# Cross attention of a four-layer Perceiver: the weighted sums of groups 0 to 3 issued in one place instead of two

## The chip, the cores and the metric

The kernel runs on one core of one Trainium2 chip, as one program of 102,356 profiled instructions. The metric is the device time of that core in microseconds (us). Its engines work through their own instruction streams at the same time and wait for each other by semaphores: TensorE (PE in the profile, PEld for its weight loads), VectorE (DVE), ScalarE (ACT), GpSimd (POOL) and the DMA queues.

## The reference, cut to what matters

The model has four layers; each has a cross attention from 64 latent rows per batch element to 1601 context rows, then a self attention and a feed-forward block, each added to `x`. There are 16 batch elements, 256 channels and 16 heads of 16 channels. The change is in the cross attention alone. Layer 1's is:

```python
x = x + _L1_xattn_ref(_layernorm(x), ctx_1024, ctx_1024, Wq, bq, Wk, bk, Wv, bv, Wo, bo)
q = split_heads(x @ Wq + bq); k = split_heads(ctx @ Wk + bk); v = split_heads(ctx @ Wv + bv)
p = softmax(einsum('bhqd,bhkd->bhqk', q, k) / sqrt(16))     # 64 x 1601 per head
out = einsum('bhqk,bhkd->bhqd', p, v) -> (64, 256) @ Wo + bo
```

Layer 0 adds a float mask to the scores, layer 2 replaces the scores of masked keys, and layers 1 and 3 have no mask.

## The kernel before, in words

`cross_attention` is written once and called for the four layers. It works in 32 halves `u` (`HALVES`): a half is one batch element and eight of its 16 heads, packed as four rows of 128 partitions (`ROWS`). A half has seven steps `i` (`STEPS`), since 1601 keys are 13 blocks of 128, two blocks to a step; a step's two blocks are called a group here, groups 0 to 6. There is no scheduler: `steps()` lists halves and steps, each engine's function walks that list, and the order in which an engine's code calls its pieces is the order in which it executes them.

What PE issues in a step, in this order:

- in steps 0 to 3 the scores of the next half, `scores(u + 1, i)` (line L474): twelve matmuls on 32-row tiles into banks 0 to 3 of PSUM. The first matmul into each bank waits until DVE's `largest` (L641 or L644) has taken the bank's scores of the step before out to `prob`.
- `turn(u, i)` (L486): eight transposes of the exponentials of group `i` into banks 4 and 5 (`TURNED`). Before them PE waits until the copy of the group before has emptied these banks.
- in steps 0, 2, 4 and 6 `make_keys(u + 2, i // 2)` (L502): a quarter of the keys of the half after next; in steps 1, 3 and 5 `make_values` (L516): two blocks of the next batch element's values. Both write bank 7 (`UNIT`), one after the other, and each waits until the one before has been taken out of it.
- `weighted(u, x)` (L531) for the groups that the table `WEIGHTED_AT` lists for the step: the exponentials of group `x`, transposed, times the values, on tiles of 32 output rows, summed in bank 6. It waits until the transposed group has been copied to `prob_t`, a ring of four slots. Groups 4 to 6 come in step 0 of the half after, with `spread_denominators` (L541) behind them.

Transposed groups 0 to 3 are copied to `prob_t` by ACT and groups 4 to 6 by DVE (`turned_copy`, L599). Of the keys, ACT takes the high part of quarters 0 and 1 (L743), DVE that of quarters 2 and 3 (L663), and DVE the low part of all (L671); the low part is the last reader of bank 7. In layer 2 one DVE instruction (L660) takes the keys out, and POOL splits them later. DVE's order in step 4 is: reciprocals of the denominators (L678), copy of group 4, high part of keys quarter 2, low part of it. ACT also takes the exponentials of the next half (L737) in steps 4 to 6.

In the last two halves no keys or values are made any more, and the layer's output projection (L563) is threaded in between.

Of the kernel before, what the change touches and what calls it, by code (L numbers as in the profile page):

```python
# [298 lines left out]
CH = len(KCH)  # L299
TURNED, HEADS, UNIT = 4, 6, 7  # L300
LAST = HALVES - 1
WEIGHTED_AT = {2: (0, 1), 4: (2, 3)}

def cross_attention(k, L, scale, mask=None, wo='Wo', bo='bo'):

# [148 lines left out]
    def pe():  # L454
# [65 lines left out]
        def weighted(u, i):  # L520
            b, g = u // 2, u % 2
            if i == 0:
                pe.wait_ge(*values_out(b, 4))
                pe.wait_ge(*values_out(b, 6))
                if u:
                    pe.wait_ge(*st.at('both', u))
            pe.wait_ge(*turned_out(u, i))
            for a, x in enumerate(blocks(i)):
                w = rows_of(x)
                for r in range(ROWS):  # L530
                    mm = pe.matmul(ps[32 * r:32 * r + 32, HEADS, g * P:(g + 1) * P],  # L531
                                   vals[b % 2][0:w, x, (ROWS * g + r) * 32:(ROWS * g + r + 1) * 32],
                                   prob_t[0:w, ring(u, i), a, r * P:(r + 1) * P], start=(x == 0), stop=(x == KT - 1))
            mm.then_inc(st['pv_mm'], 1)
# [33 lines left out]
        for u, i, attend, score, chunk, pairs in steps():  # L568
# [15 lines left out]
            if attend:  # L584
                for x in WEIGHTED_AT.get(i, ()):
                    weighted(u, x)
# [1813 lines left out]
```

## Time and profile before

| | before |
|---|---|
| time, median of 3 runs | 4147.26 us (4145.27 to 4153.11) |
| profiled execution: its time, its span | 4159.4 us, 4158.1 us |
| mean granted clock of TensorE | 0.950 |
| busy share of the span | PE 92%, PEld 77%, DVE 67%, ACT 52%, POOL 38% |

The profiled execution took 0.3% longer than the median of the timed runs; the trace is of that execution. A busy share is the mean over stages with different limits. The rows of a timeline begin with the start of a merged run of equal instructions, in us from the span's start, and its length. Runs on PE overlap a little at their ends, since matmuls are pipelined and their ends are modelled, so the distance from one start to the next is the time that a run costs.

### The profile page before, as it was taken

How to read it: one execution, taken by the hardware profiler on the slowest of the kernel's cores; microseconds unless marked ns; L12 is line 12 of the kernel's file. 1: busy time of each engine (PE TensorE's matmuls, PEld its weight loads, DVE VectorE, ACT ScalarE, POOL GpSimd, SP SyncE). 2: the span in 40 equal slices, each digit the busy share in tenths (PEclk: the TensorE clock that was granted, in tenths of full speed). 3: DMA queues.
4: the chain of work that ended last, by engine and by line, in shares of the span. 5: the costliest groups of instructions: out<-in, count | busy, mean ns of one | idle time of the engine just before them, and what ended most of it. 6: DMA issues, size and time to landing. Idle time of an engine off the chain costs nothing. (4 is left out here: it accounts for less than half of the span.)

```text
span 4158.1 us, 102356 instructions
## 1 busy us (share of the span) xinstructions
PE 3807.4 (92%) x42928; PEld 3192.4 (77%) x42928; DVE 2786.9 (67%) x7213; ACT 2149.2 (52%) x2975; POOL 1596.7 (38%) x1645
## 2 busy tenths in 40 slices
PE   7999999865999999988999999986997999999866
PEld 6888888634888888757788888865986888888656
DVE  5777777665777777753777777755446777777544
ACT  4555555453655555533445454533654555555434
POOL 3444343201322333220666655503773333322146
PEclk9999999987999999988999999986998999999978
DMA  3122123001111111000211111102542111110035
GB/s 95 49 65 57 49 65 109 17 23 39 42 37 37 41 37 33 19 30 34 66 53 53 49 64 50 33 12 94 187 147 74 37 33 41 41 33 26 13 108 173
DMA packets 125594, 235.94 MB, mean 57 GB/s; under 512 B 9920, under 2 KB 114768, under 8 KB 121296
## 3 DMA queue, kind: packets, MB, share of 16 engines
q1 hardware_dynamic: 118032, 175.58, 14.2%
q0 software_dynamic: 7104, 53.81, 3.7%
q8 instruction: 341, 5.59, 0.6%
q14 instruction: 117, 0.96, 0.1%
HBM read 208.39 MB, written 20.97 MB: 55 GB/s over the span
## 5 line engine op out<-in xcount | busy, mean ns | idle before, releaser
L599 ACT COPY prob_t<-ps 128x1024 f32<-128x1024 f32 x512 | 517.9, 1012 | 1162.8 <-PE ps L486 1162.8
L486 PE MATMUL ps<-c_ident,prob 128*128 128x128 f32 (+1 forms) x6656 | 916.4, 279 | 12.7 <-ACT prob L737 10.0
L486 PEld LDWEIGHTS ps<-c_ident,prob 128*128 128x128 f32 (+1 forms) x6656 | 717.8, 141 | 189.2 <-issue 157.6
L737 ACT ACTIVATE prob<-prob,nmx 128x1601 f32<-128x1601 f32 x512 | 828.6, 1625 | 1.2 <-DVE nmx L650 1.1
L502 PE MATMUL ps<-ctx,wk 128*128 128x400 f32 (+1 forms) x3072 | 691.5, 361 | 24.0 <-DVE vals L609 13.9
L516 PE MATMUL ps<-wv,ctx 128*128 128x256 f32 x4992 | 704.7, 289 | 3.6 <-DVE vals L609 3.1
L516 PEld LDWEIGHTS ps<-wv,ctx 128*128 128x128 f32 x4992 | 620.0, 186 | 10.8 <-DVE vals L609 4.0
L641 DVE CUSTOM_DVE_ANT_0 prob<-ps,mk 128x400 f32<-128x400 f32 (+2 forms) x1024 | 526.2, 569 | 113.1 <-PE ps L474 110.5
L644 DVE TENSOR_SCALAR_CACHE_REDUCE prob<-ps 128x400 f32<-128x400 f32 (+2 forms) x1024 | 526.1, 570 | 91.4 <-PE ps L474 91.0
L502 PEld LDWEIGHTS ps<-ctx,wk 128*128 128x128 f32 x3072 | 535.0, 191 | 47.5 <-DVE vals L609 28.3
L599 DVE COPY prob_t<-ps 128x1024 f32<-128x1024 f32 (+1 forms) x384 | 402.2, 1047 | 238.8 <-PE ps L486 238.5
L810 POOL CAST ctx<-raw_ctx 128x804 fp32r<-128x804 f32 x240 | 205.1, 855 | 736.9 <-PE ps L502 736.9
L474 PE MATMUL ps<-keys,q_parts 32*128 32x400 f32 (+1 forms) x6144 | 474.7, 379 | 5.2
L531 PE MATMUL ps<-prob_t,vals 128*32 128x128 f32 x13312 | 444.5, 275 | 1.2 <-DVE prob_t L599 1.2
L531 PEld LDWEIGHTS ps<-prob_t,vals 128*32 128x32 f32 x13312 | 339.8, 110 | 102.1 <-issue 99.2
L812 POOL TENSOR_TENSOR ctx<-raw_ctx,ctx 128x804 fp32r<-128x804 f32 x240 | 402.8, 1678 | 19.3
L852 POOL TENSOR_TENSOR diag<-c_ident,rden 128x128 f32<-128x128 f32 x512 | 188.7, 400 | 501.7 <-DVE rden L678 501.7
L474 PEld LDWEIGHTS ps<-keys,q_parts 32*128 32x128 f32 x6144 | 274.7, 184 | 137.5 <-issue 70.1
L671 DVE SCALAR_TENSOR_TENSOR keys<-ps,cols,keys 128x400 fp32r<-128x400 f32 (+2 forms) x384 | 243.4, 634 | 130.3 <-ACT keys L743 123.1
L2132 POOL TENSOR_TENSOR parts<-raw,parts 128x1368 fp32r<-128x1368 f32 (+2 forms) x70 | 205.4, 2943 | 65.7 <-ACT parts L2045 65.1
L609 ACT COPY vals<-ps 128x512 f32<-128x512 f32 x256 | 149.3, 583 | 129.0 <-PE ps L516 129.0
L2007 PE MATMUL ps<-x_parts,parts 128*114 128x256 f32 (+1 forms) x1440 | 189.1, 289 | 13.9 <-DVE x_parts L2205 7.6
(350 smaller groups left out, 4298.4 us busy)
## 6 DMA issues: line engine op xcount, KB each, us to landing
raw_ctx<-in_ctx_t SPq DMA_DIRECT2D x120, 400.0 KB, 3.3
raw_ctx<-in_ctx_t SPq DMA_DIRECT2D x60, 402.0 KB, 5.2
raw_ctx<-in_ctx_t SPq DMA_DIRECT2D x60, 399.0 KB, 3.2
mk<-in_mask_f SPq DMA_DIRECT2D x32, 400.2 KB, 5.4
mk<-in_mask_i SPq DMA_DIRECT2D x16, 800.5 KB, 4.4
sorted<-zeros SPq DMA_DIRECT2D x2, 3840.0 KB, 20.6
rows<-sorted SPq DMA_DIRECT2D x30, 256.0 KB, 4.9
done<-done SPq DMA_DIRECT2D x30, 256.0 KB, 2.3
```

The costliest lines, as they stand in the source:

```text
L474: mm = pe.matmul(ps[:, r, 0:kw], q_parts[b % 2][rows, qp, g, :], keys[g][rows, kp, k0:k0 + kw], start=(m == 0), stop=(m == 2))
L486: mm = pe.transpose(ps[0:w, turn_bank(u, i) + a, r * P:(r + 1) * P], prob[u % 2][:, r, x * P:x * P + w], cst['ident'][:])
L502: mm = pe.matmul(ps[:, to, 0:kw], wk[:, wp, c, g * P:(g + 1) * P], ctx[:, xp, c, k0:k0 + kw], start=(c == 0 and m == 0), stop=(c == C - 1 ...
L516: mm = pe.matmul(ps[0:w, to, a * D:(a + 1) * D], ctx[:, xp, c, x * P:x * P + w], wv[:, wp, c, :], start=(c == 0 and m == 0), stop=(c == C ...
L531: mm = pe.matmul(ps[32 * r:32 * r + 32, HEADS, g * P:(g + 1) * P], vals[b % 2][0:w, x, (ROWS * g + r) * 32:(ROWS * g + r + 1) * 32], prob_ ...
L599: copy(prob_t[0:w, ring(u, i), 0:nb, :], ps[0:w, turn_bank(u, i):turn_bank(u, i) + nb, :]).then_inc(st[sem], 1)
L641: v.tensor_tensor_reduce(o, ps[:, r, 0:vw], mk[b % 2][:, k0:k0 + vw], 1.0, NEG, ALU.add, ALU.max, mx[:, r, i:i + 1]).then_inc(st['s_out'], 1)
L644: v.tensor_scalar(o, ps[:, r, 0:vw], 0.0, NEG, ALU.add, ALU.max, accum_out=mx[:, r, i:i + 1]).then_inc(st['s_out'], 1)
L671: v.scalar_tensor_tensor(keys[g][:, 1, k0:k0 + vw], ps[:, key_bank(h, i), 0:vw], k.col(name + 'bk')[:, g:g + 1], keys[g][:, 0, k0:k0 + vw] ...
L737: a.activation(prob[h % 2][:, r, :], prob[h % 2][:, r, :], ACT.Exp, bias=nmx[:, r:r + 1], accum_out=den[h % 2][:, r:r + 1]).then_inc(st['e ...
L812: p.tensor_tensor(ctx[:, 1, :, columns(i)], raw, ctx[:, 0, :, columns(i)].bitcast(F32), ALU.subtract).then_inc(st['ctx_lo'], 1)
L2132: p.tensor_tensor(parts[j % 2][:, 1, w0:w1], raw[j % 2][:, w0:w1], parts[j % 2][:, 0, w0:w1].bitcast(F32), ALU.subtract).then_inc(st['w_lo ...
```

## The change

The table that tells PE in which step it issues the weighted sums of groups 0 to 3 has one entry instead of two. The four groups now come as the last work of step 3. Nothing else in the program differs, and the instruction streams of DVE, ACT, POOL and the DMA queues stay as they are.

```diff
-WEIGHTED_AT = {2: (0, 1), 4: (2, 3)}
+WEIGHTED_AT = {3: (0, 1, 2, 3)}
```

The table is read at the end of each step of PE's stream:

```python
            if attend:
                for x in WEIGHTED_AT.get(i, ()):
                    weighted(u, x)
```

PE's stream from the scores of step 2 to the end of step 4, in the first half of layer 0, before (a matmul with fp32 operands stands once here and twice in the trace, so `x16` here is `x32` there; transposes, keys, values and scores have the same counts in both):

```order
L474 MATMUL ps<-keys_7,q_parts_17 128x400 x12
L486 MATMUL ps<-c_ident,prob_13 128x128 x8
L502 MATMUL ps<-ctx,wk 128x400 x6
L531 MATMUL ps<-prob_t,vals_11 32x128 x16
L474 MATMUL ps<-keys_7,q_parts_17 128x400 x12
L486 MATMUL ps<-c_ident,prob_13 128x128 x8
L516 MATMUL ps<-wv,ctx 128x256 x12
L486 MATMUL ps<-c_ident,prob_13 128x128 x8
L502 MATMUL ps<-ctx,wk 128x400 x6
L531 MATMUL ps<-prob_t,vals_11 32x128 x16
L486 MATMUL ps<-c_ident,prob_13 128x128 x8
L516 MATMUL ps<-wv,ctx 128x256 x12
```

The same place in the changed program:

```order
L474 MATMUL ps<-keys_7,q_parts_17 128x400 x12
L486 MATMUL ps<-c_ident,prob_13 128x128 x8
L502 MATMUL ps<-ctx,wk 128x400 x6
L474 MATMUL ps<-keys_7,q_parts_17 128x400 x12
L486 MATMUL ps<-c_ident,prob_13 128x128 x8
L516 MATMUL ps<-wv,ctx 128x256 x12
L531 MATMUL ps<-prob_t,vals_11 32x128 x32
L486 MATMUL ps<-c_ident,prob_13 128x128 x8
L502 MATMUL ps<-ctx,wk 128x400 x6
L486 MATMUL ps<-c_ident,prob_13 128x128 x8
L516 MATMUL ps<-wv,ctx 128x256 x12
```

The 16 weighted sums that stood between the keys of step 2 and the scores of step 3, and the 16 that stood between the keys of step 4 and the transposes of step 5, now stand together between the values of step 3 and the transposes of step 4. The keys of step 2 are followed at once by the scores of step 3, and the keys of step 4 at once by the transposes of step 5.

DVE's stream in the same half, from the end of step 3 on, which is the same in both programs: largest score, reciprocals, copy of group 4, high and low part of keys quarter 2, copy of group 5.

```order
L650 TENSOR_REDUCE nmx<-mx 128x4
L678 RECIPROCAL rden<-den_21 128x4
L599 COPY prob_t<-ps 128x1024
L663 TENSOR_SCALAR keys_6<-ps,cols 128x400
L671 SCALAR_TENSOR_TENSOR keys_6<-ps,cols,keys_6 128x400
L599 COPY prob_t<-ps 128x1024
```

On DVE nothing moved.

## Rows read from the trace of the kernel before

**Rows 1.** Windows, layers 0, 1: PE, PEld, DVE, ACT, POOL busy us (instructions), clock, DMA

```profile
59.40:776.50 717.10, 705.21 (x8649) 601.32 (x8650) 539.92 (x1496) 409.44 (x528) 277.53 (x288) 0.99 0.23 62
1049.40:1767.30 717.90, 705.76 (x8649) 601.86 (x8650) 540.11 (x1496) 409.34 (x528) 213.88 (x273) 1.00 0.13 35
```

**Rows 2.** Waits of PE over the span: total us, times, longest

```profile
PE ps L486 <- DVE prob_t L599: 1.8, 4, 0.5
```

**Rows 3.** Timeline of PE, layer 0, half 7: start us, length us, work

```profile
223.87 1.33 PE L474 MATMUL ps<-keys,q_parts 32*128 32x400 f32 x12
...
225.98 1.35 PE L502 MATMUL ps<-ctx,wk 128*128 128x400 f32 x6
227.25 1.08 PE L531 MATMUL ps<-prob_t,vals 128*32 128x128 f32 x32
228.27 0.82 PE L474 MATMUL ps<-keys,q_parts 32*128 32x400 f32 x12
229.02 1.09 PE L486 MATMUL ps<-c_ident,prob 128*128 128x128 f32 x8
229.87 1.66 PE L516 MATMUL ps<-wv,ctx 128*128 128x256 f32 x12
231.36 1.03 PE L486 MATMUL ps<-c_ident,prob 128*128 128x128 f32 x8
232.19 1.36 PE L502 MATMUL ps<-ctx,wk 128*128 128x400 f32 x6
233.48 1.08 PE L531 MATMUL ps<-prob_t,vals 128*32 128x128 f32 x32
234.49 1.09 PE L486 MATMUL ps<-c_ident,prob 128*128 128x128 f32 x8
235.34 1.67 PE L516 MATMUL ps<-wv,ctx 128*128 128x256 f32 x12
236.90 0.65 PE L486 MATMUL ps<-c_ident,prob 128*65 128x128 f32 x4
```

**Rows 4.** Timeline of DVE, same half

```profile
226.72 0.57 DVE L641 CUSTOM_DVE_ANT_0 prob<-ps,mk 128x400 f32<-128x400 f32 x1
...
227.99 0.63 DVE L671 SCALAR_TENSOR_TENSOR keys<-ps,cols,keys 128x400 fp32r<-128x400 f32 x1 [0.69 <-ACT keys L743]
...
232.43 1.22 DVE L599 COPY prob_t<-ps 128x1024 f32<-128x1024 f32 x1 [0.94 <-PE ps L486]
233.59 0.64 DVE L663 TENSOR_SCALAR keys<-ps,cols 128x400 fp32r<-128x400 f32 x1
234.26 0.63 DVE L671 SCALAR_TENSOR_TENSOR keys<-ps,cols,keys 128x400 fp32r<-128x400 f32 x1
235.62 1.22 DVE L599 COPY prob_t<-ps 128x1024 f32<-128x1024 f32 x1 [0.73 <-PE ps L486]
```

**Rows 5.** Timeline of ACT, same half: copy of transposed group 3

```profile
230.15 1.02 ACT L599 COPY prob_t<-ps 128x1024 f32<-128x1024 f32 x1 [2.19 <-PE ps L486]
```

**Rows 6.** Page, part 5: the weighted sums' weight loads

```profile
L531 PEld LDWEIGHTS ps<-prob_t,vals 128*32 128x32 f32 x13312 | 339.8, 110 | 102.1 <-issue 99.2
```

**Rows 7.** Timeline of PE, layer 0: values followed by scores

```profile
200.08 1.67 PE L516 MATMUL ps<-wv,ctx 128*128 128x256 f32 x12
201.68 0.82 PE L474 MATMUL ps<-keys,q_parts 32*128 32x400 f32 x12
```

**Rows 8.** Timeline of PE and DVE, layer 2, a half's steps 2 to 5

```profile
2344.55 1.34 PE L502 MATMUL ps<-ctx,wk 128*128 128x400 f32 x6
...
2353.92 1.66 PE L516 MATMUL ps<-wv,ctx 128*128 128x256 f32 x12
...
2352.17 0.63 DVE L660 SCALAR_TENSOR_TENSOR kf<-ps,cols,kept 128x400 f32<-128x400 f32 x1
```

**Rows 9.** Timeline of PE, layer 0: keys followed by scores

```profile
238.09 1.27 PE L502 MATMUL ps<-ctx,wk 128*128 128x400 f32 x6
239.29 0.83 PE L474 MATMUL ps<-keys,q_parts 32*128 32x402 f32 x12
```

## The prediction

> **What bounds the kernel now.** I read the windows of the cross attentions first. From the first to the last transpose of layer 0, PE is busy for 705.21 of 717.10 us, at a granted clock of 0.99, and layer 1 has the same numbers within a microsecond [rows 1]; DVE has 540 us of work there and ACT 409. So PE's stream sets the time, and the change only permutes this stream. The waits of PE say that nothing near the change is late today: over the whole span the transposes (L486) waited four times for a copy of `prob_t` by DVE, 1.8 us in all [rows 2]. That list hides one kind of wait, one that falls inside a run: in half 7 scores and transposes of step 2 take 2.11 us (223.87 to 225.98), those of step 3, the same work, 1.60 (228.27 to 229.87) [rows 3]. The 0.51 between them is scores waiting for banks while the run is under way.
>
> Then I read one half row by row on PE and on DVE [rows 3, 4]. What the reader is to see: the two weighted runs of 1.01 to 1.02 us (227.25 to 228.27, and 233.48 to 234.49) stand exactly where a bank is being emptied. The second one covers DVE. The transposes of step 4 start at 231.36; DVE begins to copy them at 232.43, then takes the high and the low part of the keys of step 4, until 234.26 + 0.63 = 234.89. PE's transposes of step 5 (234.49) need the first of these three, since they write the banks that the copy empties, and the values of step 5 (235.34) need the third, since they write bank 7. Both find them done with 0.84 us (234.49 less 232.43 + 1.22) and 0.45 us to spare. That margin is smaller than the weighted run that gives it.
>
> A release costs about 0.06 us: the transposes of step 6 start at 236.90, 1.56 after the values before them, where those of step 4 came 1.49 after theirs; the copy they need ends at 235.62 + 1.22 = 236.84 [rows 3, 4]. So they waited some 0.07, and 0.06 lies between end and start.
>
> **The change, part by part.** I count from the start of the keys of step 2 to the start of the values of step 5. Before: 235.34 - 225.98 = 9.36 us [rows 3].
>
> 1. Keys of step 2, now followed by scores: 1.27, as now (225.98 to 227.25) [rows 3].
> 2. Scores of step 3: 0.75 and a wait. They would start at 227.25; DVE's last of four passes over the scores of step 2 ends at 226.72 + 0.57 = 227.29, and 0.06 for the release is 227.35 [rows 4]. The fourth bank is 0.1 late: 0.85. Bounds: 0.75 (the other three banks' work hides it), and 0.75 + 0.51 = 1.26, what they cost in step 2 [rows 3].
> 3. Transposes of step 3: 0.85 (229.02 to 229.87).
> 4. Values of step 3: bank 7 must be free of the keys of step 2, whose low part ends at 227.99 + 0.63 = 228.62 [rows 4]; the values now come at 225.98 + 1.27 + 0.85 + 0.85 = 228.95, so it is. They cost 1.49 before transposes (229.87 to 231.36), but 1.60 before a run on narrow tiles (200.08 to 201.68) [rows 7]. Weighted sums are on narrow tiles too: I take 1.60, bounds 1.49 and 1.60.
> 5. All 64 weighted records at once. A run of 32 costs 1.01; its weight loads take 110 ns each, four tiles side by side [rows 6], which is 8 x 0.11 = 0.88, and 0.13 is left for its edges. Together they are 16 x 0.11 + 0.13 = 1.89. Bounds: 2 x 1.01 = 2.02 and 16 x 0.11 = 1.76. They need group 3 in `prob_t`: ACT's copy starts 230.15 - 229.02 = 1.13 after the transposes and takes 1.02 [rows 5], while 0.85 + 1.60 = 2.45 lie between. No wait.
> 6. From the transposes of step 4 to the values of step 5. DVE is what decides. It starts a copy 1.13 after the start of transposes that follow weighted sums (234.49 to 235.62), starts the next instruction 1.16 after that (232.43 to 233.59), the low part 0.67 later (233.59 to 234.26), which lasts 0.63, and the release is 0.06 [rows 3, 4]: 3.65. PE's own work would take 0.84 for the transposes, 1.20 for the keys (I take the pair of rows in which keys go to another run without a weighted sum, 238.09 to 239.29) [rows 9], and 0.85: 2.89. So PE waits first about 0.37 at the transposes of step 5 (copy ended and released at 1.13 + 1.22 + 0.06 = 2.41, PE there at 2.04), then about 0.39 at the values (free at 3.65, PE there at 2.41 + 0.85 = 3.26). Now the same stretch takes 235.34 - 231.36 = 3.98, with a weighted run of 1.01 in it.
>
> Sum: 1.27 + 0.85 + 0.85 + 1.60 + 1.89 + 3.65 = 10.11, against 9.36: **0.75 us more per half**. Of what follows, one thing gets better: the transposes of step 6 lose their 0.07 of waiting, because the values before them are later than the copy. I count that in the 15 halves of a layer in which no wait on the copy of values comes right behind.
>
> In layer 2 the keys of step 4 are taken out by one instruction instead of two (0.63, L660) [rows 8], so bank 7 is free at 1.13 + 1.16 + 0.63 + 0.06 = 2.98, before PE is there at 3.26. Only the first wait is left: 6.46 + 3.26 = 9.72, against 2353.92 - 2344.55 = 9.37 [rows 8]: 0.35 more.
>
> Halves 0 to 29 of 32 have keys in step 4. Layers 0, 1 and 3 call the same code there, and layer 1's stretch is as long as layer 0's [rows 1]: 3 x 30 x 0.75 - 3 x 15 x 0.07 = 64 us. Layer 2: 30 x 0.35 = 10.5. Halves 30 and 31 have no keys and wait for exponentials and copies anyway; I take them at nothing, and at most one weighted run, 1.01, either way: eight halves, 8 us. ACT's exponentials begin earlier than now, since values and scores of step 3 do, so nothing is late there; the DMA and POOL streams don't move against the keys that release them.
>
> Total: **75 us**. The profiled execution's 4159.4 would become 4234; its 0.3% above the median is no part of the change, so the median of 4147.3 becomes 4222.
>
> One rule of the Trainium skill stands against this sign. The page TensorEngine Tiling (Array Packing), Key Properties, says that changing the tiling mode, not just the tile, drains TensorE. By it the change should gain: full tiles, 32-column tiles and 32-row tiles follow each other here, and between the two ends of my count the mode changes five times before and four times after. The rows agree that a change of shape costs something (0.11 at the values, 0.13 at the edges of a weighted run), and none of them prices a drain by itself. Left to this rule alone, the time would fall; that is the first rival.
>
> **The rivals.**
>
> *The permutation is free, and PE keeps the edge that it saves.* Without any wait the sum is 1.27 + 0.75 + 0.85 + 1.60 + 1.89 + 2.89 = 9.25: 0.11 less per half, 120 x 0.11 = 13 us, 4134, faster by 0.3%. It decides this way if the two waits of part 6 come to less than 0.11 together. The rule on drains speaks for it, and that PE shows no wait there now. Against it: DVE's three instructions are in fixed order behind the transposes, and 3.65 is made of their own durations.
>
> *It does nothing that can be measured*: gain and waits cancel within 8 us, 4147. That needs waits of about 0.1 per half, a seventh of what the rows give.
>
> *Only the first wait appears, in all layers*: the keys' two instructions find DVE earlier than I think, and bank 7 is free in time. Then each half costs 0.35, 120 x 0.35 = 42 us, 4189. For it: DVE stood idle for 0.94 before the copy of step 4 [rows 4]. Against it: that idle time is waiting for these same transposes, so it can't be used.
>
> *The scores of step 3 wait as those of step 2 do*: 0.5 instead of 0.1, which adds 120 x 0.4 = 48 us, 4270. For it: DVE is only 0.1 short there. Against it: in step 2 DVE is held up by taking out the half before, and nothing like that stands in step 3.
>
> **How the numbers follow.** My sum 0.70; first rival 0.06; no difference 0.05; first wait alone 0.11; scores too 0.08. The sum's own bounds are 0.75 - 0.13 - 0.11 - 0.10 = 0.41 per half with layer 2 near nothing (about 4182), and 0.75 + 0.13 with layer 2 at 0.48 and the 8 us of the last halves (about 4246). The range of 4185 to 4255 leaves out the two cases near or under the time before and most of the scores' case. A difference under 0.2%, 8 us, can't be told from none here: the three runs lie 0.19% apart. Faster by more than that 0.05, within it 0.05, slower 0.90.
>
> **What the profile of the changed kernel would show.** In the list of PE's waits, the transposes (L486) on DVE's copy of `prob_t` about 120 times, some 0.3 to 0.4 each, and the values (L516) on DVE's low keys (L671) about 90 times, near 0.4; no such wait of values in layer 2. A weighted run of 64 near 1.9 from start to start. Scores of step 3 near 0.85. From keys of step 2 to values of step 5, 10.1 in layer 0 and 9.7 in layer 2. I am wrong if the copy of step 4 starts earlier than 1.1 after its transposes, if a run of 64 is far from 1.9, or if waits move into steps 0 to 2, which I leave as they are.

## The result, and the profile after

The changed kernel takes 4225.33 us (median of 4 runs, 4220.83 to 4226.52) against 4147.33: slower by 78 us, a ratio of 1.0178 with an interval of 1.0166 to 1.0190. Forecast were 4222 and a range of 4185 to 4255.

The four cross attentions hold all of it. Windows from the first to the last transpose of each layer; the rows are layer 0, layer 2 and the sum over the four, for the kernel before:

```profile
59.40:766.00 706.60, 701.85 (x8598) 598.99 (x8602) 532.68 (x1477) 407.37 (x526) 273.78 (x286) 1.00 0.22 62
...
2010.10:2735.20 725.10, 718.52 (x8598) 607.80 (x8602) 530.95 (x1451) 371.74 (x465) 410.58 (x514) 1.00 0.16 49
...
sum 2846.60, PE 2825.29 PEld 2406.35 DVE 2129.16 ACT 1593.66 POOL 1104.69; mean PE 706.32 PEld 601.59 DVE 532.29 ACT 398.41 POOL 276.17
```

and the same for the changed kernel:

```profile
59.20:786.40 727.20, 709.93 (x8598) 604.64 (x8601) 527.80 (x1477) 407.54 (x525) 274.03 (x286) 1.00 0.22 60
...
2045.90:2786.60 740.70, 727.17 (x8598) 613.75 (x8602) 535.96 (x1451) 371.94 (x465) 411.10 (x514) 1.00 0.15 48
...
sum 2923.60, PE 2858.41 PEld 2429.08 DVE 2119.70 ACT 1594.34 POOL 1105.95; mean PE 714.60 PEld 607.27 DVE 529.93 ACT 398.59 POOL 276.49
```

The sums differ by 77.0 us: 20.6 in layer 0, 15.6 in layer 2. The granted clock is 1.00 in both. (The windows of [rows 1] run some 10 us past the last transposes; these end at them.) The spans of the two profiled executions differ by only 67.1, because the one before was 12 us above its median, outside these stages.

PE in half 7 of layer 0, from the scores of step 2 on, as in [rows 3]:

```profile
228.45 1.33 PE L474 MATMUL ps<-keys,q_parts 32*128 32x400 f32 x12
...
230.56 1.35 PE L502 MATMUL ps<-ctx,wk 128*128 128x400 f32 x6
231.84 0.91 PE L474 MATMUL ps<-keys,q_parts 32*128 32x400 f32 x12
232.68 1.09 PE L486 MATMUL ps<-c_ident,prob 128*128 128x128 f32 x8
233.53 1.67 PE L516 MATMUL ps<-wv,ctx 128*128 128x256 f32 x12
235.13 1.95 PE L531 MATMUL ps<-prob_t,vals 128*32 128x128 f32 x64
237.01 1.09 PE L486 MATMUL ps<-c_ident,prob 128*128 128x128 f32 x8
237.86 1.34 PE L502 MATMUL ps<-ctx,wk 128*128 128x400 f32 x6
239.43 1.09 PE L486 MATMUL ps<-c_ident,prob 128*128 128x128 f32 x8 [0.22 <-DVE prob_t L599]
240.64 1.68 PE L516 MATMUL ps<-wv,ctx 128*128 128x256 f32 x12
```

DVE beside it, as in [rows 4]:

```profile
238.15 1.23 DVE L599 COPY prob_t<-ps 128x1024 f32<-128x1024 f32 x1 [2.67 <-PE ps L486]
239.29 0.63 DVE L663 TENSOR_SCALAR keys<-ps,cols 128x400 fp32r<-128x400 f32 x1
239.95 0.63 DVE L671 SCALAR_TENSOR_TENSOR keys<-ps,cols,keys 128x400 fp32r<-128x400 f32 x1
```

From the keys of step 2 (230.56) to the values of step 5 (240.64) it is 10.08 us, where it was 9.36. The transposes of step 5 start at 239.43, 0.05 after the copy's end at 238.15 + 1.23; the values start at 240.64, 0.06 after the end of the low keys at 239.95 + 0.63. So both start as soon as DVE has released what they need.

PE's waits, as in [rows 2]:

```profile
PE ps L486 <- DVE prob_t L599: 30.0, 128, 0.5
```

It was 1.8 us in four waits. No wait of the values on L671 is in this list, which is that of PE's matmuls. The list of its weight loads (PEld) has one, and its time was 1.6 us, in six waits, in the kernel before:

```profile
PEld ps L516 <- DVE keys L671: 33.6, 96, 0.4
```

### The profile page after: what moved, and what is told of

Read it like the earlier page. It is cut to its first block and busy times, and to the rows that moved or that the text cites. A ratio compares the mean times of both kernels' runs of the same rounds, so it can differ in the third digit from the quotient of the medians.

```text
span 4225.2 us, 102356 instructions
## 1 busy us (share of the span) xinstructions
PE 3833.9 (91%) x42928; PEld 3211.6 (76%) x42928; DVE 2775.1 (66%) x7213; ACT 2150.6 (51%) x2975; POOL 1598.2 (38%) x1645
## 5 line engine op out<-in xcount | busy, mean ns | idle before, releaser
L474 PE MATMUL ps<-keys,q_parts 32*128 32x400 f32 (+1 forms) x6144 | 493.1, 380 | 5.2
L531 PE MATMUL ps<-prob_t,vals 128*32 128x128 f32 x13312 | 417.4, 275 | 0.0
L474 PEld LDWEIGHTS ps<-keys,q_parts 32*128 32x128 f32 x6144 | 289.4, 183 | 150.2 <-issue 75.9
L531 PEld LDWEIGHTS ps<-prob_t,vals 128*32 128x32 f32 x13312 | 347.6, 110 | 51.4 <-issue 34.0
L671 DVE SCALAR_TENSOR_TENSOR keys<-ps,cols,keys 128x400 fp32r<-128x400 f32 (+2 forms) x384 | 243.5, 634 | 129.8 <-ACT keys L743 122.7
```

What stands on the lines that cost most here:

```text
L474: mm = pe.matmul(ps[:, r, 0:kw], q_parts[b % 2][rows, qp, g, :], keys[g][rows, kp, k0:k0 + kw], start=(m == 0), stop=(m == 2))
L671: v.scalar_tensor_tensor(keys[g][:, 1, k0:k0 + vw], ps[:, key_bank(h, i), 0:vw], k.col(name + 'bk')[:, g:g + 1], keys[g][:, 0, k0:k0 + vw] ...
```

## The experiments

Times of one group of runs are compared with the kernel before in the same group.

**One of the two moves alone.** Second move alone:

```diff
-WEIGHTED_AT = {2: (0, 1), 4: (2, 3)}
+WEIGHTED_AT = {2: (0, 1), 3: (2, 3)}
```

> Groups 2 and 3 alone are moved, from the end of step 4 to the end of step 3; groups 0 and 1 stay in step 2. Theory (the weighted run behind the keys of step 4 covered DVE's copy and keys, and losing it is the whole cost): from keys of step 2 to values of step 5 it takes 1.27 + 1.01 + 0.75 + 0.85 + 1.58 + 1.01 + 3.62 = 10.09 us in layer 0 against 9.36, and 0.34 more in layer 2: about 73 us, 4220, and the waits of the change are all there. Rival (each of the two moves costs its half, since each takes a run of work from between two things that wait for each other): about 39 us, 4186.

Measured 4238.8, ratio 1.0217 (1.0200 to 1.0234). The rival is out: this move alone costs more than both together. In half 7 the transposes of step 5 wait as in the changed kernel and the values come 3.63 after the transposes of step 4 (238.41 to 242.04). That is 90 us over the kernel before, 17 more than my sum. The windows from first to last transposes give 18.0 more than before in layer 2, where I expected 10, and 22.5 in layer 0, where I expected 21; part of layer 2's is found below, and the rest I did not follow up.

First move alone:

```diff
-WEIGHTED_AT = {2: (0, 1), 4: (2, 3)}
+WEIGHTED_AT = {3: (0, 1), 4: (2, 3)}
```

> Groups 0 and 1 alone are moved, from the end of step 2 to the end of step 3; groups 2 and 3 stay in step 4. Theory: no wait at step 5; what is left is 0.1 at the scores of step 3 and 0.1 for values before narrow tiles, 0.19 per half: 23 us, 4170. Rival (each move costs its half): about 39 us, 4186. Second rival (scores of step 3 wait as long as those of step 2): 0.5 per half more, over 4200.

Measured 4174.4, ratio 1.0063 (1.0046 to 1.0080), 26 us over the kernel before, where the theory had 23; the two rivals are out. In its half 7, scores of step 3 take 0.85 and values before weighted sums 1.59, and step 5 has no wait:

```profile
227.89 0.92 PE L474 MATMUL ps<-keys,q_parts 32*128 32x400 f32 x12
228.74 1.10 PE L486 MATMUL ps<-c_ident,prob 128*128 128x128 f32 x8
229.59 1.66 PE L516 MATMUL ps<-wv,ctx 128*128 128x256 f32 x12
231.18 1.08 PE L531 MATMUL ps<-prob_t,vals 128*32 128x128 f32 x32
```

The two moves alone cost 90 and 26 us, 116, and together 78. The values' 0.10 before narrow tiles is in both of the single moves, and the joined run has one pair of edges, 0.13, where these have two: 0.23 in 120 halves is 28 of the 38 us (31.5 in the windows of the four layers). The rest is not followed up.

**One wait taken away at a time, by other banks.** In the changed kernel, the transposes of step 5 go to banks 0 and 1:

```diff
-        return 0 if u == LAST and i % 2 else TURNED
+        return 0 if i == 5 or u == LAST and i % 2 else TURNED
```

> The changed kernel, with the transposes of step 5 written to banks 0 and 1, which the scores have left by then, so that they need not wait for DVE's copy of group 4. Theory (the two waits stand in one DVE queue, and the second ends at the same time whether or not the first is there): layers 0, 1 and 3 gain nothing, since the values of step 5 still wait for bank 7 until 3.62 after the transposes of step 4; layer 2, which has only the first wait, gains 0.35 x 30 = 10 us: 4215. Rival (two waits that add): 0.37 x 120 = 44 us less, 4181.

Measured 4222.6, ratio 1.0181 (1.0164 to 1.0198), 74 us over the kernel before: not to be told from the changed kernel's 78. PE, half 7:

```profile
236.94 1.09 PE L486 MATMUL ps<-c_ident,prob 128*128 128x128 f32 x8
237.78 1.34 PE L502 MATMUL ps<-ctx,wk 128*128 128x400 f32 x6
238.96 1.04 PE L486 MATMUL ps<-c_ident,prob 128*128 128x128 f32 x8
240.56 1.68 PE L516 MATMUL ps<-wv,ctx 128*128 128x256 f32 x12 [0.55 <-DVE keys L671]
```

The transposes of step 5 no longer wait (238.96, 1.18 behind the keys), and the values come 3.62 after the transposes of step 4 all the same. Now the second wait shows in the row. Layer 0 is as long as in the changed kernel (727.2), layers 1 and 3 are 0.8 and 0.7 us shorter, and the rival is out. Layer 2 got 5.2 us shorter, not 10; that is taken up below.

In the changed kernel, the values of step 5 go to bank 2:

```diff
+        if b and n % 3 == 2:
+            return 2
         return (TURNED, UNIT, TURNED + 1)[n % 3] if b == 0 else UNIT
...
+            if h >= 2 and i == 3:
+                bank(2)
             free[to] = keys_out(h, i)
```

> The changed kernel, with the values of step 5 written to bank 2, which the scores have left by then, so that they need not wait for DVE's keys of step 4; the keys of step 6 are made to wait for the copy of these values as they do now. Theory: the second wait goes and the first stays, 0.36 x 90 = 32 us less, 4193, and layer 2 stays as it is. Rival (the first wait alone was the cost): no difference, 4225.

Measured 4193.4, ratio 1.0118 (1.0100 to 1.0136): 45 us over the kernel before instead of 78, 33 less, as the theory has it. The transposes of step 5 still wait, and the values follow them after 0.85:

```profile
236.90 1.09 PE L488 MATMUL ps<-c_ident,prob 128*128 128x128 f32 x8 [0.23 <-DVE prob_t L603]
237.75 1.66 PE L520 MATMUL ps<-wv,ctx 128*128 128x256 f32 x12
```

**Both waits taken away**, by both edits together.

> The changed kernel with both step 5 banks of the two runs before (transposes to banks 0 and 1, values to bank 2; the keys of step 6 still wait for the copy of these values). Theory (two waits for one DVE queue, of which the later one covers the earlier): taking both away gives more than the sum of taking each away alone, which was 3 and 32 us; the values of step 5 come 2.89 after the transposes of step 4 instead of 3.62, about 65 us less in all, 4160. Rival (the two waits are separate and add): 35 us less, 4190.

Measured 4151.7, ratio 0.9998 (0.9989 to 1.0008). The edits took 4 and 33 of the 78 us away one by one and take all 78 together, where the theory had 65. In the windows of layers 0, 1 and 3, where both waits stand, it is 1.5 and 29.4 us one by one and 68.6 together: what taking away the earlier wait gives, the later one takes back. That the time is the same as before is in part a coincidence: these three layers are 2.3 to 2.5 us shorter than before each, and layer 2 is 8.0 longer (733.1), for the reason found below. PE, layer 0:

```profile
231.27 1.09 PE L488 MATMUL ps<-c_ident,prob 128*128 128x128 f32 x8
232.12 1.34 PE L506 MATMUL ps<-ctx,wk 128*128 128x400 f32 x6
233.30 1.04 PE L488 MATMUL ps<-c_ident,prob 128*128 128x128 f32 x8
234.09 1.66 PE L520 MATMUL ps<-wv,ctx 128*128 128x256 f32 x12
```

From the transposes of step 4 to the values of step 5 it takes 2.82, where the prediction put PE's own work at 2.89. And the control, the kernel before with the same two edits:

> The kernel before with the same two bank changes. Theory (they only take waits away, and the kernel before has none at step 5 apart from 0.07 at the transposes of step 6): 4144, no difference that can be told. Rival (other banks make the step faster whatever stands in it): as much less as in the changed kernel, about 65 us, 4082.

Measured 4145.2, ratio 0.9983 (0.9973 to 0.9992): 7 us less (6.2 in the windows), where I expected 3. In half 7 the transposes of step 6 come 1.50 after the values of step 5 (234.71 to 236.21) instead of 1.56, and the next keys 2.64 after them (237.35) instead of 2.75: 0.11 in 15 halves of four layers is 6.6 us. So the two edits don't make the step faster beyond the small waits that the kernel before had behind it, and the rival is out.

**All four groups behind the keys of step 4.**

```diff
-WEIGHTED_AT = {2: (0, 1), 4: (2, 3)}
+WEIGHTED_AT = {4: (0, 1, 2, 3)}
```

> All four groups at the end of step 4, behind the keys, so that the whole run of 64 covers DVE's queue. But DVE's copy of group 4 goes into the ring slot of group 0, so it now waits for the first of these sums, and starts 2.85 after the transposes of step 4 instead of 1.13. Theory (what counts is when DVE's queue ends against PE's next need, not how much PE work stands in between): the values of step 5 come 5.37 after the transposes of step 4, of which PE's own work is 4.86; with 0.1 at the scores of step 3 that is 0.47 per half more than before in layers 0, 1 and 3 and 0.07 in layer 2, 44 us, 4191. Rival (a run behind the keys of step 4 is cover, and 64 is better cover than 32): 0.04 less per half than before, 4143.

Measured 4207.0, ratio 1.0129 (1.0112 to 1.0146). The rival, by which PE work behind the keys is cover and more of it is better cover, is out by 59 us. DVE's copy of group 4 now waits for PE itself:

```profile
212.32 1.22 DVE L599 COPY prob_t<-ps 128x1024 f32<-128x1024 f32 x1 [2.48 <-PE ps L531]
213.46 0.62 DVE L663 TENSOR_SCALAR keys<-ps,cols 128x400 fp32r<-128x400 f32 x1
214.12 0.63 DVE L671 SCALAR_TENSOR_TENSOR keys<-ps,cols,keys 128x400 fp32r<-128x400 f32 x1
```

It starts 2.91 after the transposes of step 4 (209.41), released by a weighted sum (L531), since group 4 goes to the ring slot of group 0; the values come at 214.81, 5.40 after those transposes, for which I had 5.37. The time is 55 us over the kernel before, 11 more than my sum; layer 2, which got 10.6 us longer than before (735.7) and not 2, has most of that.

**Layer 2: what else is late.** In layer 2 of the changed kernel the scores of step 1 in even halves had grown from 1.31 (2338.08 to 2339.39 before) to 1.67 (2380.77 to 2382.44), and DVE's mask instruction (L365), which stands ahead of the masked scores, from 0.98 to 1.35. DVE and POOL at one of them, in the changed kernel:

```profile
2377.10 1.35 DVE L365 TENSOR_SCALAR mk<-mk 128x1601 f32<-128x1601 int32 x1
...
2376.00 1.60 POOL L812 TENSOR_TENSOR ctx<-raw_ctx,ctx 128x800 fp32r<-128x800 f32 x1
```

and with the transposes of step 5 in banks 0 and 1, where PE comes sooner:

```profile
2374.84 1.78 DVE L365 TENSOR_SCALAR mk<-mk 128x1601 f32<-128x1601 int32 x1
...
2374.16 1.61 POOL L812 TENSOR_TENSOR ctx<-raw_ctx,ctx 128x800 fp32r<-128x800 f32 x1
```

Both times the mask ends 0.85 after POOL's split of the context ends (2378.45 after 2377.60, 2376.62 after 2375.77). The split comes behind the split of the keys of step 4 and four diagonal products in POOL's order. So I put the diagonals first:

```diff
         for u, i, attend, score, chunk, pairs in steps():
             b = u // 2 + 1
+            if i == 4 and attend:
+                p.wait_ge(*st.at('rden', u + 1))
...
             if chunk is not None and mask == 'fill':
                 keys_parts(u + 2, chunk)
```

> The changed kernel, with POOL's four diagonal products of step 4 issued before its split of the keys instead of behind it, which matters in layer 2 alone. In the changed kernel's layer 2 the scores of step 1 in even halves take 1.68 instead of 1.31, because DVE's mask instruction (L365) lasts 1.35 instead of 0.98. Theory (it is slowed while POOL's split of the context runs beside it, and that split now ends later against PE, since it stands behind the keys and the diagonals): the split ends 1.4 earlier, the mask instruction is back near 1.0, the scores of step 1 near 1.3, layer 2 about 5 us shorter. Rival (the mask instruction waits or is slowed for another reason): it stays at 1.35.

One run, 4217.9. The mask instruction over layer 2 (least, median, most, in ns), in the changed kernel and then with this edit:

```profile
L365 DVE TENSOR_SCALAR mk<-mk x16: 1140/1352/1659, 2012.4 to 2708.8; 128x1601 f32<-128x1601 int32 x16
```

```profile
L365 DVE TENSOR_SCALAR mk<-mk x16: 983/983/2262, 2010.8 to 2703.2; 128x1601 f32<-128x1601 int32 x16
```

Its median is back at 0.98, the scores of step 1 are at 1.31, and layer 2 takes 735.9 instead of 740.7. One run can't show 5 us of 4200, but the rows of the stage do.

**Versions without the waits.** With both bank edits the keys of step 6 need not wait either for the copy of step 5's values; the added `bank(2)` wait is left out from here on.

The kernel before with both bank edits:

> The kernel before with both step 5 bank changes, and without the wait that held the keys of step 6 back until the copy of the values of step 5. Theory: the keys of step 6 find bank 7 free since DVE's keys of step 4 and lose their wait; in the halves without a third block of values behind step 6 this was about 0.5 between transposes and keys, 60 halves: 30 us less than with the wait, 4115. Rival (DVE's queue moves the wait to the next step): no less than with the wait, 4145.

Measured 4111.1, ratio 0.9906 (0.9889 to 0.9923): 38 us under the kernel before, 31 more than with the wait, as the theory has it.

The changed kernel with both bank edits:

> The changed kernel with both bank changes and without that wait. Theory (with the waits gone the order of the weighted sums hardly counts: the scores of step 3 and the values before narrow tiles cost 0.2, the joined run and its edges give 0.2 back): 1.07 - 0.49 in 60 halves, 35 us less than with the wait, 4117, within 8 us of the kernel before with the same banks. Rival (one place is worse in itself): as far above that kernel as the change was above before, about 75 us.

Measured 4107.8, ratio 0.9897 (0.9881 to 0.9914): the rival is out, and the two places can't be told apart by time. By stage they can. Layer 0 and layer 2 of the kernel before with the edits:

```profile
58.80:754.80 696.00, 694.58 (x8598) 599.00 (x8600) 531.91 (x1477) 407.52 (x525) 273.77 (x286) 1.00 0.23 63
...
1985.60:2698.50 712.90, 709.80 (x8598) 605.65 (x8602) 530.20 (x1451) 371.88 (x465) 410.69 (x514) 1.00 0.16 50
```

and of the changed kernel with them:

```profile
58.40:751.50 693.10, 691.75 (x8598) 606.34 (x8602) 522.75 (x1477) 407.58 (x525) 273.98 (x286) 1.00 0.23 63
...
1976.90:2700.90 724.00, 719.93 (x8598) 618.29 (x8602) 542.43 (x1451) 371.94 (x465) 410.79 (x514) 1.00 0.16 49
```

The joined place is 2.9 us better in layer 0 (and 3.2 and 3.1 in layers 1 and 3), 0.10 per half, and 11.1 worse in layer 2. With POOL's diagonals first, in the kernel before with the edits:

> The first of these, with POOL's diagonal products of step 4 issued before its split of the keys. Theory (in layer 2 POOL's split of the context runs beside DVE's mask instruction once PE is faster): layer 2 alone gets shorter, by 5 to 8 us, 4108. Rival: the mask instruction is as fast with either order here, no difference.

Measured 4107.3, ratio 0.9897 (0.9880 to 0.9913). The rival is right here: layer 2 takes 714.4, not less than 712.9, because the mask was not slowed in that order (0.985 at the median without the edit too). In the changed kernel with the edits:

> The changed kernel with both bank changes, without the wait of the keys of step 6, and with POOL's diagonals of step 4 ahead of its split of the keys. Theory: in layer 2 the mask instruction, 1.90 with POOL's split of the context beside it, is back at 0.98, even halves lose about 0.8 each, 12 us: 4096, and the place of the change is then the better one in all four layers, by 0.1 per half against the kernel before with the same edits (4107). Rival (layer 2 is late for another reason): 4107, no difference.

Measured 4095.4, ratio 0.9862 (0.9846 to 0.9879), 57 us ahead of the kernel before in its group and the fastest version run. The mask's median is 0.99, and the rival is out. Layers 0 and 2:

```profile
59.20:751.80 692.60, 691.26 (x8598) 605.74 (x8601) 522.70 (x1477) 407.38 (x525) 273.81 (x286) 1.00 0.22 63
...
1980.80:2692.20 711.40, 708.30 (x8598) 614.45 (x8602) 529.68 (x1451) 371.70 (x465) 411.21 (x514) 1.00 0.15 50
```

With the waits gone and POOL's order changed, the joined place is the better one in all four layers: the windows sum to 2790.5 us here, against 2801.7 in the kernel before with the bank edits and 2803.3 with POOL's order changed as well.

## Why the prediction was right

*The edges of the runs.* Forecast for half 7: 1.27 and 0.85 for keys and scores, 0.85, 1.60 for the values, 1.89 for the joined run. Measured: 1.28, 0.84, 0.85, 1.60, 1.88. Pricing a run by what stands next to it, rather than by its mean, is what made these right; the joined run came from 16 weight loads of 0.11 and one pair of edges.

*DVE's queue decides from there.* Forecast 3.65 from the transposes of step 4 to the values of step 5, measured 240.64 - 237.01 = 3.63, with the copy 1.14 after the transposes and both releases at 0.05 to 0.06. The runs that took the waits away one at a time show that it is one queue that releases PE at two points: taking away the earlier wait gave 1.5 us in layers 0, 1 and 3, the later one 29.4, both 68.6.

*The first rival, a free permutation with its edge saved*, was wrong for this kernel. With the waits gone, the joined place is 0.10 per half better in layers 0, 1 and 3, close to the rival's 0.11, but that closeness is luck, since the terms are others. In half 7 of the two versions without the waits, the scores of step 3 lose 0.11 (0.86 against 0.75), which the rival left out, and the values 0.08 (1.59 against 1.51); the joined run saves 0.13 (1.89 against 2.02), and the transposes and keys between it and the values of step 5 save 0.15 (2.82 against 2.97), of which the sum had 0.08. Here the Trainium skill's page TensorEngine Tiling (Array Packing), Key Properties, on draining at a change of tiling mode, agrees in sign: one change fewer per half and 0.10 us less. No row prices a drain by itself, so that the drains are the cause of the saving is not shown.

*The scores of step 3* lost 0.1, as forecast, and not 0.5.

*Mis-sized: layer 2.* Forecast 10.5 us, measured 15.6. The step that failed is the sentence that "the DMA and POOL streams don't move against the keys that release them". They don't; but PE's steps behind the keys moved closer to them, so POOL's work, which starts from the keys, ended later against everything else, and a DVE instruction in step 6 ran into it. That cost 0.36 in each of 15 even halves, 5.4 us, and went away when POOL's order was changed. Layers 0, 1 and 3 took 20.6, 20.5 and 20.3 more than before instead of 21.4 each, since the stretch of half 7 takes 10.08 and not 10.11. The two errors nearly cancel, so that the sum of 75 us came within 2 of the 77.0 of the stages is partly luck.

*Where the profile shows the waits.* I expected the values' wait on L671 some 90 times in the list of PE's waits, near 0.4 each. The list of matmuls doesn't have it, though transposes of step 5 to values take 1.21 instead of 0.85: the modelled end of the transposes (239.43 + 1.09 = 240.52) covers all but 0.12 of it. With the first wait taken away it is listed at 0.55. The list of weight loads has it as forecast, 90 times more than before, some 0.35 each. Neither list gives the copy's wait at its size: it costs 0.38 in half 7 (keys to transposes 1.57, and 1.18 to 1.20 without a wait), and is listed there at 0.22 for the matmuls and 0.56 for the weight loads. The distance between starts is the measure here; the lists say who waits for whom, and both have to be read.

## What to carry to other kernels

Before moving a piece of work from between two others, look for what another engine does during that piece, and add up that engine's instructions until its last release; PE had 0.45 us to spare under a run of 1.01 that looked like nothing but work. Of two waits on one in-order queue, the later takes back what removing the earlier gives, so an experiment that removes one of them and gains nothing doesn't prove it harmless. Where such a wait is for a buffer, look for another buffer that is idle in that step: here the banks that the scores had left gave back 78 us, while the place of the work is worth 0.10 in a half, 9.2 us over layers 0, 1 and 3. And judge a place of the work again once the waits are gone: the one that was 78 us worse here became the better one.

## What the runs showed of the hardware

DVE's mask instruction (128x1601, its operands in SBUF alone) took 0.98 us when it started after POOL's split of the context had ended, and longer when the split (1.60) was already running: 1.35 when it started 1.10 behind the split's start, 1.78 at 0.68, and 1.90 at 0.56 (the version with both bank edits). In all of these it ended 0.84 to 0.86 after the split. In the kernel before it was the other way round: the mask came first and took its 0.98, and POOL's cast of the keys, started during it, took 1.21 instead of 0.52:

```profile
2334.41 0.98 DVE L365 TENSOR_SCALAR mk<-mk 128x1601 f32<-128x1601 int32 x1
...
2334.56 1.21 POOL L826 CAST keys<-kf 128x399 fp32r<-128x399 f32 x1 [0.39 <-DVE kf L660]
```

So the later one seems to stand still rather than both running slower. The Trainium skill's page SBUF — State Buffer, section SBUF: two separate sides, says that DVE and GpSimd share a pair of ports by an exclusive lock, held for a whole instruction, which DVE takes in a two-port mode or with two inputs in SBUF. By that rule the loser ends a fixed time after the winner, and these rows agree; in which mode the mask runs, no row shows. I had not expected that moving TensorE's work would bring the two together.
